# A transformer tower with three expert layers: the router keeps a table of rows for each tile, and results go back in token order

## The chip, the cores and the metric

The kernel runs on one core of a Trainium2 chip. The metric is the device time of one execution, in microseconds (us). Three executions of the kernel before took 1542.08, 1545.52 and 1546.46 us, so its median is 1545.52 us.

## The reference, cut to what matters

The input is 16 images, cut into 1024 tokens of 192 float32 numbers. The tokens go through patch embedding and four layers of attention (or a mixer) and feed-forward. In the first three layers the feed-forward is a mixture of experts; this is the part that the change touches. For layer l, with x the normed tokens:

```
logits = x @ gate                     # 1024 x E
prob   = softmax(logits)
picks  = the C experts of highest prob    # C = 3 (one is the shared expert of its own), 2, 2
y      = sum over the picks of gate_value * expert(x)
h      = h + y                        # and a bias weighted by the gates in layers 0 and 1
```

Layer 0 (called m0) has 16 experts of 192 to 384 to 192 with a norm between, and a shared expert that all tokens use; layer 1 (m1) has 16 experts of 192 to 768 to 192; layer 2 (m2) has 32 experts of four products (192, 512, 512, 64, 192). All in float32. After them come the mixer and a last layer of splines (kan), which the change leaves alone.

## The kernel before, in words

Each layer is a row of stages, and each stage is a block: all engines finish it before any starts the next. For an expert layer there are three, and a stage ahead that ends in a norm.

**The norm ahead** (class Norm, L150 to L277) leaves the normed tokens in T.xn, 8 tiles of 128 tokens, and makes the router's logits.

**The router** (route_stage, L876 to L1041). VectorE works out for each of a token's C picks a slot: the experts' rows stand one expert behind the other, each padded to whole tiles of 128 rows. TensorE helps with two products for the ranks (L920, L921). With the slots known (L999), GpSimd scatters the tokens' rows to DRAM, into slots_x, by 8 x C indirect DMAs of 128 rows (L1038), 24 in m0 and 16 in m1 and m2, and waits until all have landed. Meanwhile VectorE makes expert_of (L1001 to L1011: which expert a tile belongs to, and how many rounds of four tiles are used); SyncE waits for it and loads the weights of the first four tiles (load_first, L870: 8, 12 and 16 DMAs). VectorE ends with the gates, L1013 to L1028. In m0 the router's engines also do the shared expert (shared_expert, L1433): TensorE's first layer before the rank products, its second layer after them, VectorE's norm (L1498 to L1509) after the gates.

**The expert loop** (expert_loop, L1172, with pipelined, L1130). The work is in rounds of U = 4 tiles, two pairs to a round. A turn is one pass over the list of steps of an engine, each step with a lag: in turn q a step of lag 1 works on pair q - 1. In m0 TensorE's turn is turn_h (lag 2), layer1 (1), turn_x (0), layer2 (2); VectorE's is moments (1), copy_x (0), normalise (1), copy_y (2); GpSimd's is inverse_root (1) and store_y (2). Two rounds are written out, the others are a loop in hardware with a test whether the round is used. m0 runs 8 rounds, m1 6, m2 9. SyncE loads a tile's 128 rows from slots_x by a plain DMA (load_x, L1189) and weights by the expert's number (L867). GpSimd stores a tile's results by a plain DMA to slots_y (L1234), one after the other without a wait between.

**The combine stage** (combine_stage, L1044). GpSimd gathers the results of each token tile and pick from slots_y by indirect DMAs (L1092), 24, 16 and 16 of them, and between them does the norm's power (L215, L221). VectorE first adds the bias products (L1114, m0 and m1), then for each of 8 tiles C multiply-adds (L1120), and a norm.

```
for t in range(NT):
    for k in range(m.C):
        pool.indirect_dma_start(y[:, t, k, :], None, T.slots_y,
            bass.IndirectOffsetOnAxis(m.slots[:, k, t:t + 1], 0)).then_inc(m.s_gathered[t], 16)
```

At the start, in attention0_stage (L300), SyncE fills both DRAM buffers with zeros.

## Time and profile before

| | us |
|---|---|
| median of three executions | 1545.52 |
| the profiled execution, its own time | 1543.13 |
| its span | 1541.4 |
| TensorE busy, share of the span | 80% |
| VectorE, ScalarE, GpSimd busy | 42%, 29%, 18% |
| TensorE's mean granted clock, of full speed | 0.836 |

The profile is of one execution. TensorE is called PE there, its weight load PEld, VectorE DVE, ScalarE ACT, GpSimd POOL, SyncE SP. Times in it count from the span's start. The granted clock is 0.5 where TensorE runs at 1.2 GHz, and 1 where it runs at 2.4 GHz. "Idle before" names what ended an engine's wait.

### The profile page before, as it was taken

The page shows a single profiled execution, that of the slowest core. Times are in us where ns is not written, and L with a number is a line of the kernel's source. Part 1 is how long each engine was busy: PE and PEld are TensorE (multiplying, and loading weights), DVE is VectorE, ACT ScalarE, POOL GpSimd, SP SyncE. Part 2 cuts the span into 40 slices and gives each one's busy share as a digit, 9 for nine tenths or more (in the row PEclk, how much of TensorE's full clock was granted, in tenths as well). Part 3 has the DMA queues.
Part 4 walks back from the last instruction along what each step waited for, and adds up shares of the span by engine and source line. Part 5 has one row for each costly group of instructions (what it writes and reads, how often), then busy time and mean ns, then how long its engine had stood idle before and what let it go on. Part 6 is the DMA issues. An engine that isn't in the chain of part 4 may idle for free. (4 is left out here: it accounts for less than half of the span.)

```text
span 1541.4 us, 22843 instructions
## 1 busy us (share of the span) xinstructions
PE 1226.7 (80%) x7280; PEld 952.2 (62%) x7280; DVE 653.2 (42%) x1682; ACT 449.7 (29%) x1059; POOL 276.3 (18%) x363
## 2 busy tenths in 40 slices
PE   6856996386299848816999999087689799999998
PEld 5634664176199716716889899034466344469998
DVE  3452553555111244441111111359343744569990
ACT  1323442042133213202323323033232423245430
POOL 1133333521411142130000000531211000000000
PEclk8866998566599855557999999588589899999999
DMA  7732882100589420035867884103100222212121
GB/s 236 222 104 88 253 261 85 46 2 1 179 259 309 161 67 1 1 119 163 274 229 256 270 273 171 46 3 62 20 1 0 109 82 82 75 62 83 62 82 42
DMA packets 86457, 186.63 MB, mean 121 GB/s; under 512 B 17895, under 2 KB 50251, under 8 KB 80110
## 3 DMA queue, kind: packets, MB, share of 16 engines
q1 hardware_dynamic: 76158, 164.04, 33.8%
q0 software_dynamic: 9792, 20.07, 4.0%
q10 hardware_dynamic: 432, 1.57, 0.3%
q8 instruction: 41, 0.67, 0.2%
q14 instruction: 34, 0.28, 0.1%
HBM read 159.25 MB, written 26.39 MB: 120 GB/s over the span
## 5 line engine op out<-in xcount | busy, mean ns | idle before, releaser
L2247 PE MATMUL ps<-kan_basis,kan_w 128*128 128x512 f32 x384 | 166.9, 598 | 8.9 <-DVE kan_basis L2227 8.9
L2255 PEld LDWEIGHTS ps<-kan_w,kan_basis 128*128 128x128 f32 x1024 | 166.4, 190 | 1.0 <-issue 1.0
L2255 PE MATMUL ps<-kan_w,kan_basis 128*128 128x192 f32 x1024 | 166.8, 326 | 0.3 <-PE ps L2255 0.3
L1377 PE MATMUL ps<-m_h,m2e_w 128*128 128x128 f32 x1152 | 134.3, 278 | 8.1 <-issue 7.4
L2227 DVE SCALAR_TENSOR_TENSOR kan_basis<-kan_knot,kan_spline 128x1024 f32<-128x1024 f32 (+1 forms) x112 | 106.9, 989 | 76.3 <-PE ps L2247 72.0
L1377 PEld LDWEIGHTS ps<-m_h,m2e_w 128*128 128x128 f32 x1152 | 132.4, 194 | 10.5 <-issue 9.4
L2247 PEld LDWEIGHTS ps<-kan_basis,kan_w 128*128 128x128 f32 x384 | 73.6, 192 | 101.7 <-issue 101.5
L1218 DVE COPY m2e_xsT<-ps 128x128 f32<-128x128 f32 x36 | 10.2, 283 | 181.1 <-PE ps L1207 181.1
L1407 ACT ACTIVATE m_h<-ps,m2e_w 128x128 f32<-128x128 f32 x144 | 41.2, 368 | 140.7 <-PE ps L1377 140.7
L236 PE MATMUL ps<-consts,xn 128*96 128x128 f32 x96 | 27.9, 398 | 60.3 <-DVE xn L200 60.3
L1038 POOL DMA_INDIRECT slots_x_out<-xn,m_slots x56 | 56.4, 1007 | 79.2 <-DVE m_slots L999 63.1
L2164 ACT ACTIVATE kan_near<-kan_dist 128x1024 f32<-128x1024 f32 (+1 forms) x28 | 24.5, 876 | 140.9 <-DVE kan_dist L2198 140.9
L215 POOL TENSOR_TENSOR n_rstd<-n_var,power 128x1 f32<-128x1 f32 x64 | 37.5, 590 | 152.9 <-DVE n_var L187 152.5
L1234 POOL DMA_DIRECT2D slots_y_out<-m2e_y x36 | 19.5, 543 | 252.3 <-DVE m2e_y L1229 249.2
L1331 ACT ACTIVATE m_h<-ps,m1e_w 128x128 f32<-128x128 f32 x144 | 38.5, 400 | 70.9 <-PE ps L1282 70.9
L236 PEld LDWEIGHTS ps<-consts,xn 128*96 128x96 f32 x96 | 12.5, 179 | 72.1 <-DVE xn L200 69.0
L269 ACT ACTIVATE x<-ps 96x256 f32<-96x256 f32 x48 | 18.2, 380 | 121.6 <-PE ps L236 121.5
L1400 ACT ACTIVATE m_h<-ps,m2e_w 128x128 f32<-128x128 f32 x144 | 39.2, 383 | 37.8 <-PE ps L1282 37.8
L1572 ACT ACTIVATE m_hT<-ps,m0e_w 128x128 f32<-128x128 f32 x96 | 35.3, 461 | 46.1 <-PE ps L1547 46.1
L1323 PE MATMUL ps<-m1e_w,m_h 128*128 128x192 f32 x288 | 48.7, 326 | 0.0
L1323 PEld LDWEIGHTS ps<-m1e_w,m_h 128*128 128x128 f32 x288 | 46.5, 190 | 0.1
L1277 PE MATMUL ps<-m1e_xsT,m1e_w 128*128 128x128 f32 x288 | 37.7, 292 | 4.0 <-ACT m_h L1331 2.8
(460 smaller groups left out, 2298.1 us busy)
## 6 DMA issues: line engine op xcount, KB each, us to landing
m2e_w<-in_e_w SPq DMA_DIRECT2D x36, 1154.0 KB, 7.6
m1e_w<-in_e_w SPq DMA_DIRECT2D x24, 576.0 KB, 5.4
kan_w<-in_kan_w SPq DMA_DIRECT2D x12, 1024.0 KB, 4.9
kan_w<-in_kan_w SPq DMA_DIRECT2D x16, 768.0 KB, 4.2
m0e_w<-in_e_w SPq DMA_DIRECT2D x32, 336.0 KB, 3.9
m0e_w<-in_e_w SPq DMA_DIRECT2D x32, 291.0 KB, 3.5
m1e_w<-in_e_w SPq DMA_DIRECT2D x24, 387.0 KB, 5.2
m2e_w<-in_e_w SPq DMA_DIRECT2D x36, 258.0 KB, 2.9
```

The costliest lines, as they stand in the source:

```text
L215: pool.tensor_tensor(self.rstd[:, t:t + 1], self.var[:, t:t + 1], power, ALU.pow).then_inc(self.s_rstd, 1)
L236: mm = pe.transpose(T.ps[0:DC, bank, col + c * P:col + (c + 1) * P], src[:, t, c * DC:(c + 1) * DC], T.ident)
L1038: pool.indirect_dma_start(T.slots_x, bass.IndirectOffsetOnAxis(m.slots[:, k, t:t + 1], 0), T.xn[:, t, :], None).then_inc(m.s_scattered, 16)
L1277: pe.matmul(out(u, j), w1[:, u, j * P:(j + 1) * P], xsT[:, u, 0, :], start=starts_bank(j), stop=False)
L1323: mm = pe.matmul(out, h1[:, u, j * P:(j + 1) * P], w2[:, u, j * D:(j + 1) * D], start=(j == 0), stop=(j == FC - 1))
L1331: act.activation(h1[:, u, j * P:(j + 1) * P], layer1_out(u, j), ACT.Gelu, bias=w1[:, u, F + j:F + j + 1]).then_inc(s_g, 1)
L1377: mm = pe.matmul(out, w23[:, u, k * F + j * P:k * F + (j + 1) * P], h1[:, u, k * P:(k + 1) * P], start=(k == 0), stop=(k == FC - 1))
L1400: act.activation(h1[:, u, j * P:(j + 1) * P], layer1_out(u, j), ACT.Gelu, bias=w1[:, u, F + j:F + j + 1]).then_inc(s_g1, 1)
L1407: act.activation(h2[:, u, j * P:(j + 1) * P], T.ps[:, 4 * (u % 2) + 2, j * P:(j + 1) * P], ACT.Gelu, bias=w23[:, u, B2 + j:B2 + j + 1]).th ...
L2227: dve.scalar_tensor_tensor(basis[:, b % RING, 0:n], knot[:, u, 0:n], ROUND + k, spline[:, u, 0:n], ALU.is_equal, ALU.mult).then_inc(s_basi ...
L2247: mm = pe.matmul(T.ps[:, 4 * half + j, :], w[:, i % WRING, k * HID + j * P:k * HID + (j + 1) * P], basis[:, b % RING, 0:HALF], start=start ...
L2255: mm = pe.matmul(T.ps[:, 4 * half + t, 0:D], basis[:, b % RING, c * HALF + t * P:c * HALF + (t + 1) * P], w[:, i % WRING, (2 * k + c) * D: ...
```

## The change

- The DRAM buffers are now rows_x, 1025 rows in token order (row 0 is zeros), and rows_y, 4 x 1025 rows: a token's result for pick k is row stride * (token + 1) + k, with stride 4 in m0 and 2 in m1 and m2.
- The norm ahead stores T.xn to rows_x by two plain DMAs of SyncE.
- The router scatters nothing. VectorE makes two sets of 0/1 matrices, and TensorE multiplies them (8 x C products of 128 x 128 by 128 x tiles, tiles = 40, 32, 48), which gives row_of: for each slot the row of rows_y, and by a division token_of. VectorE waits for them before the gates.
- In the expert loop GpSimd gathers each tile's rows by an indirect DMA and stores the results by another. Each store first waits until the store before it has landed. The list of GpSimd is load, store, load, store, for the two tiles of a pair. All steps but the load get one turn more of lag, three rounds are written out instead of two, and VectorE copies the two columns of the table for each tile.
- The combine stage loads the results with 8 plain DMAs of SyncE, and GpSimd keeps the powers alone.

```diff
@@ -242,6 +244,14 @@
...
+    def store_rows(self, sp):
+
+        for half in range(2):
+            tiles = slice(half * NT // 2, (half + 1) * NT // 2)
+            sp.wait_ge(self.s_xn, tiles.stop)
+            sp.dma_start(self.T.rows_x[1:, :].rearrange("(t p) d -> p t d", p=P)[:, tiles, :], self.T.xn[:, tiles, :]
+                         ).then_inc(self.route.s_rows, 16)
...
@@ -297,10 +307,11 @@
...
-                for slots in (T.slots_x, T.slots_y):
-                    sp.dma_start(slots.rearrange("(n p) d -> p n d", p=P),
-                                 T.zeros[:, :].unsqueeze(1).to_broadcast([P, slots.shape[0] // P, D])
-                                 ).then_inc(T.s_cleared, 16)
+                sp.dma_start(T.rows_x[0:1, :], T.zeros[0:1, :]).then_inc(T.s_cleared, 16)
+                sp.dma_start(T.rows_y[0:4, :], T.zeros[0:4, :]).then_inc(T.s_cleared, 16)
+                sp.dma_start(T.rows_y[4:, :].rearrange("(n p) d -> p n d", p=P),
+                             T.zeros[:, :].unsqueeze(1).to_broadcast([P, 4 * NT, D])).then_inc(T.s_cleared, 16)
+                norm.store_rows(sp)
...
@@ -871,6 +892,13 @@
...
+
+
+def whole_part(chain, dve, out, numbers, unit):
+
+    chain(dve.tensor_scalar(out, numbers, 1.0 / unit, 0.5 / unit - 0.5, ALU.mult, ALU.add))
+    chain(dve.tensor_scalar(out, out, ROUND, None, ALU.add))
+    chain(dve.tensor_scalar(out, out, ROUND, None, ALU.subtract))
 
 
 def route_stage(nc, T, m, weights, meanwhile=None):
@@ -920,6 +954,13 @@
...
+                pe.wait_ge(s_rt, 1)
+                for n in range(C * NT):
+                    if n % NT == 0:
+                        pe.wait_ge(s_wi, n // NT + 1)
+                    mm = pe.matmul(T.ps[:, 0, 0:m.tiles], is_within[:, n, :], row_in_tile[:, n, :],
+                                   start=(n == 0), stop=(n == C * NT - 1))
+                mm.then_inc(s_row, 1)
                 if meanwhile:
                     meanwhile["pe"](pe)
...
@@ -936,6 +977,8 @@
...
                 sp.wait_ge(s_map, 1)
                 weights.load_first(sp)
+                sp.wait_ge(m.s_rows, 32)
+                sp.wait_ge(T.s_cleared, 48)
...
@@ -994,9 +1037,25 @@
...
-                chain(dve.tensor_reduce(slot_f[:, :, :].rearrange("p c t -> p (c t)"),
-                                        slot_of[:, :, :, :].rearrange("p c t e -> p (c t) e"), AX_X, ALU.add))
-                dve.tensor_copy(m.slots[:, :, :], slot_f[:, :, :]).then_inc(s_sl, 1)
+                chain(dve.tensor_reduce(slot_f[:, :], slot_of[:, :, :, :].rearrange("p c t e -> p (c t) e"),
+                                        AX_X, ALU.add))
+
+                whole_part(chain, dve, tile_at[:, :], slot_f[:, :], P)
+                chain(dve.scalar_tensor_tensor(within[:, :], tile_at[:, :], -float(P), slot_f[:, :],
+                                               ALU.mult, ALU.add))
+                in_tiles = [P, C * NT, m.tiles]
+                chain(dve.tensor_tensor(
+                    row_in_tile[:, :, :], T.consts[:, C_IOTA:C_IOTA + m.tiles].unsqueeze(1).to_broadcast(in_tiles),
+                    tile_at[:, :].unsqueeze(2).to_broadcast(in_tiles), ALU.is_equal))
+                dve.tensor_tensor(row_in_tile[:, :, :], row_in_tile[:, :, :],
+                                  T.consts[:, m.col:m.col + C * NT].unsqueeze(2).to_broadcast(in_tiles),
+                                  ALU.mult).then_inc(s_rt, 1)
+                for k in range(C):
+                    part = slice(k * NT, (k + 1) * NT)
+                    dve.tensor_tensor(is_within[:, part, :],
+                                      T.consts[:, C_IOTA:C_IOTA + P].unsqueeze(1).to_broadcast([P, NT, P]),
+                                      within[:, part].unsqueeze(2).to_broadcast([P, NT, P]),
+                                      ALU.is_equal).then_inc(s_wi, 1)
...
@@ -1009,6 +1068,12 @@
...
                 dve.tensor_copy(m.expert_of[:, :], map_f[:, :]).then_inc(s_map, 1)
+
+                dve.wait_ge(s_row, 1)
+                chain(dve.tensor_copy(row_f[:, :], T.ps[:, 0, 0:m.tiles]))
+                whole_part(chain, dve, part_f[:, :], row_f[:, :], m.stride)
+                dve.tensor_copy(m.row_of[:, :], row_f[:, :])
+                chain(dve.tensor_copy(m.token_of[:, :], part_f[:, :]))
 
                 for k in range(K):
                     chain(dve.tensor_copy(m.gate[:, k, :], best[:, :, k]))
@@ -1029,17 +1094,6 @@
...
-            @block.gpsimd
-            def _(pool):
-                pool.wait_ge(s_sl, 1)
-                pool.wait_ge(T.s_cleared, 32)
-                for t in range(NT):
-                    for k in range(C):
-                        pool.indirect_dma_start(
-                            T.slots_x, bass.IndirectOffsetOnAxis(m.slots[:, k, t:t + 1], 0),
-                            T.xn[:, t, :], None).then_inc(m.s_scattered, 16)
-                pool.wait_ge(m.s_scattered, 16 * NT * C)
...
@@ -1053,11 +1107,13 @@
...
-            if bias is not None:
-
-                @block.sync
-                def _(sp):
-                    sp.dma_start(b[:, :], bias).then_inc(s_b, 16)
+            @block.sync
+            def _(sp):
+                rows = T.rows_y[m.stride:m.stride * (N_TOK + 1), :].rearrange("(t p k) d -> p t k d", p=P, k=m.stride)
+                for t in range(NT):
+                    sp.dma_start(y[:, t, :, :], rows[:, t, 0:m.C, :]).then_inc(m.s_gathered[t], 16)
+                    if t == 0 and bias is not None:
+                        sp.dma_start(b[:, :], bias).then_inc(s_b, 16)
...
@@ -1088,10 +1144,6 @@
             @block.gpsimd
             def _(pool):
                 for t in range(NT):
-                    for k in range(m.C):
-                        pool.indirect_dma_start(
-                            y[:, t, k, :], None, T.slots_y,
-                            bass.IndirectOffsetOnAxis(m.slots[:, k, t:t + 1], 0)).then_inc(m.s_gathered[t], 16)
                     if t >= 3:
                         norm.pool(pool, t - 3)
                     if t >= 6:
@@ -1115,7 +1167,7 @@
...
-                    dve.wait_ge(m.s_gathered[t], 16 * m.C)
+                    dve.wait_ge(m.s_gathered[t], 16)
                     for k in range(m.C):
...
@@ -1124,7 +1176,7 @@
...
 
 U = 4
-LAG = 2
+LAG = 3
 
 
 def pipelined(eng, m, steps, at_end=None):
@@ -1144,10 +1196,10 @@
...
-    for i in range(2):
+    for i in range(3):
         for q in range(2):
             turn(i, q, first_pair=-2 * i)
-    with eng.Fori(2, rounds) as i:
+    with eng.Fori(3, rounds) as i:
         with eng.If(i < used):
...
@@ -1181,16 +1237,24 @@
...
-        def load_x(sp, at, tiles):
+        x_at, y_at = sb("x_at", [P, U], U32), sb("y_at", [P, U], U32)
...
+        def load_x(pool, at, tiles):
             for u in tiles:
                 if not at.first:
-                    sp.wait_ge(s_tp, at.after(u, back=U))
-                sp.dma_start(x[:, u, :], T.slots_x[bass.ds(at.i * (U * P) + u * P, P), :]).then_inc(s_x[u], 16)
+                    pool.wait_ge(s_tp, at.after(u, back=U))
+                wait_alone(pool, s_xi, at.after(u), s_waited)
+                pool.indirect_dma_start(x[:, u, :], None, T.rows_x, bass.IndirectOffsetOnAxis(x_at[:, u:u + 1], 0)
+                                        ).then_inc(s_x[u], 16)
+
+        def place_x(dve, at, tiles):
+            for u in tiles:
+                if not at.first:
+                    dve.wait_ge(s_x[u], 16 * at.i)
+                dve.tensor_copy(x_at[:, u:u + 1], m.token_of[:, bass.ds(at.i * U + u, 1)]).then_inc(s_xi, 1)
...
@@ -1226,23 +1290,31 @@
...
                     dve.wait_ge(s_out[u], 16 * at.i)
+                dve.tensor_copy(y_at[:, u:u + 1], m.row_of[:, bass.ds(at.i * U + u, 1)])
                 dve.tensor_copy(y[:, u, :], T.ps[:, 4 * (u % 2) + 3, 0:D]).then_inc(s_y, 1)
 
         def store_y(pool, at, tiles):
             for u in tiles:
-                pool.wait_ge(s_y, at.after(u))
-                pool.dma_start(T.slots_y[bass.ds(at.i * (U * P) + u * P, P), :], y[:, u, :]).then_inc(s_out[u], 16)
+                if u > 0:
+                    pool.wait_ge(s_out[u - 1], 16 * (at.i + 1))
+                elif not at.first:
+                    pool.wait_ge(s_out[U - 1], 16 * at.i)
+                wait_alone(pool, s_y, at.after(u), s_waited)
+                pool.indirect_dma_start(T.rows_y, bass.IndirectOffsetOnAxis(y_at[:, u:u + 1], 0), y[:, u, :], None
+                                        ).then_inc(s_out[u], 16)
...
+                 place_x=place_x, turn_x=turn_x, copy_x=copy_x, copy_y=copy_y,
+                 x_in_y_out=[(0, one_of(0, load_x)), (LAG, one_of(0, store_y)),
+                             (0, one_of(1, load_x)), (LAG, one_of(1, store_y))])
...
-                loads = [(0, load_x)] + [(0, load_w(n, *steps["layer1_done"])) for n in range(first)]
+                loads = [(0, load_w(n, *steps["layer1_done"])) for n in range(first)]
                 pipelined(sp, m, loads + [(1, load_w(n, s_ymm)) for n in range(first, len(weights.bufs))])
...
@@ -1331,8 +1403,8 @@
...
-        return {"pe": [(1, layer1), (0, S["turn_x"]), (2, layer2)], "act": [(1, gelu)],
-                "dve": [(0, S["copy_x"]), (2, S["copy_y"])], "pool": [(2, S["store_y"])],
+        return {"pe": [(2, layer1), (1, S["turn_x"]), (3, layer2)], "act": [(2, gelu)],
+                "dve": [(0, S["place_x"]), (1, S["copy_x"]), (3, S["copy_y"])], "pool": S["x_in_y_out"],
...
@@ -1599,10 +1672,10 @@
...
-        return {"pe": [(2, turn_h), (1, layer1), (0, S["turn_x"]), (2, layer2)],
-                "act": [(2, scale_h), (1, gelu)],
-                "dve": [(1, moments), (0, S["copy_x"]), (1, normalise), (2, S["copy_y"])],
-                "pool": [(1, inverse_root), (2, S["store_y"])], "dve_first": dve_first, "late_weights": 1,
+        return {"pe": [(3, turn_h), (2, layer1), (1, S["turn_x"]), (3, layer2)],
+                "act": [(3, scale_h), (2, gelu)],
+                "dve": [(0, S["place_x"]), (2, moments), (1, S["copy_x"]), (2, normalise), (3, S["copy_y"])],
+                "pool": [(2, inverse_root)] + S["x_in_y_out"], "dve_first": dve_first, "late_weights": 1,
                 "layer1_done": (s_1, 1)}
...
@@ -2304,18 +2377,19 @@
...
-        slots = max(m.tiles for m in (T.m0, T.m1, T.m2)) * P
-        T.slots_x = nc.dram_tensor("slots_x_out", (slots, D), F32, kind="Internal").ap()
-        T.slots_y = nc.dram_tensor("slots_y_out", (slots, D), F32, kind="Internal").ap()
+        T.rows_x = nc.dram_tensor("rows_x_out", (N_TOK + 1, D), F32, kind="Internal").ap()
+        T.rows_y = nc.dram_tensor("rows_y_out", (4 * (N_TOK + 1), D), F32, kind="Internal").ap()
...
-            m.s_scattered, = sems(nc, ctx, m.name, "scattered")
+            m.s_rows, = sems(nc, ctx, m.name, "rows_stored")
...
-            m.slots = sb(f"{m.name}_slots", [P, m.C, NT], U32)
+            m.token_of = sb(f"{m.name}_token_of", [P, m.tiles], U32)
+            m.row_of = sb(f"{m.name}_row_of", [P, m.tiles], U32)
...
```

The lists of m2 get the same lag and the same new steps. The 0/1 matrices and the constants (stride * (token + 1) + k) take new columns of the constants.

## Rows read from the trace of the kernel before

**Rows 1.** Busy time by stretch: the expert loops and combine stages.

```profile
core 0: us, PE busy (x) PEld busy (x) DVE busy (x) ACT busy (x) POOL busy (x), PEclk, DMA share, GB/s
135.30:257.90 122.60, 103.99 (x480) 73.61 (x480) 59.53 (x194) 50.73 (x129) 36.86 (x64) 0.92 0.67 198
257.90:300.30 42.40, 12.36 (x40) 7.79 (x40) 20.19 (x64) 4.21 (x10) 28.11 (x32) 0.50 0.21 57
410.80:533.30 122.50, 109.50 (x912) 104.89 (x913) 20.23 (x72) 39.83 (x145) 13.06 (x24) 0.95 0.72 232
533.30:564.30 31.00, 12.36 (x40) 7.78 (x40) 18.38 (x57) 4.21 (x10) 20.03 (x24) 0.50 0.19 51
702.80:977.40 274.60, 250.66 (x2160) 232.72 (x2160) 43.04 (x145) 81.66 (x289) 19.52 (x36) 0.95 0.66 218
977.40:1010.40 33.00, 4.85 (x16) 2.05 (x16) 17.68 (x72) 4.73 (x16) 24.31 (x32) 0.50 0.18 48
```

**Rows 2.** Timeline of the first and third combine stages, VectorE: start, duration, what.

```profile
265.43 0.36 DVE L1114 TENSOR_TENSOR h<-ps,h 128x192 f32<-128x192 f32 x1 [0.28 <-PE ps L1074]
...
294.94 1.33 DVE L1120 SCALAR_TENSOR_TENSOR h<-m0c_y,m_gate,h 128x192 f32<-128x192 f32 x3 [0.72 <-DMA m0c_y<-slots_y_out,m_slots]
...
1001.61 0.87 DVE L1120 SCALAR_TENSOR_TENSOR h<-m2c_y,m_gate,h 128x192 f32<-128x192 f32 x2
```

**Rows 3.** Timeline of the first router, GpSimd and VectorE.

```profile
100.22 1.48 POOL L1038 DMA_INDIRECT slots_x_out<-xn,m_slots  x1 [27.47 <-DVE m_slots L999]
...
126.60 0.36 DVE L1512 TENSOR_TENSOR h<-ps,h 128x192 f32<-128x192 f32 x1 [1.15 <-PE ps L1475]
...
130.31 0.96 POOL L1038 DMA_INDIRECT slots_x_out<-xn,m_slots  x1 [0.30 <-issue]
```

**Rows 4.** Timeline of the second router, queues of SyncE and GpSimd.

```profile
387.80 0.34 SPq L867 DMA_DIRECT2D m1e_w<-in_e_w  x1
...
401.31 0.34 SPq L867 DMA_DIRECT2D m1e_w<-in_e_w  x1
...
404.42 0.96 POOL L1038 DMA_INDIRECT slots_x_out<-xn,m_slots  x1 [0.30 <-issue]
```

**Rows 5.** Timeline, prices: two VectorE instructions and a small product, which is two passes.

```profile
104.61 0.17 DVE L1028 TENSOR_SCALAR m_gates<-m_gates 128x8 f32<-128x8 f32 x1
...
533.32 1.76 DVE L1109 TENSOR_TENSOR h<-h,xn 128x1536 f32<-128x1536 f32 x1 [6.63 <-PEq L1240]
...
77.30 0.59 PE L252 MATMUL ps<-e_gate,x 97*128 97x16 f32 x2
...
77.72 0.59 PE L253 MATMUL ps<-e_gate,x 96*128 96x16 f32 x2
```

**Rows 6.** Timeline of the start of the second expert loop.

```profile
410.81 3.75 SPq L1193 DMA_DIRECT2D m1e_x<-slots_x_out  x6
...
412.79 0.47 PE L1206 MATMUL ps<-consts,m1e_x 128*128 128x128 f32 x1 [31.72 <-DMA m1e_x<-slots_x_out]
```

**Rows 7.** Timeline of the first expert loop, one turn, GpSimd and VectorE.

```profile
202.46 1.16 POOL L1234 DMA_DIRECT2D slots_y_out<-m0e_y  x2 [1.44 <-DVE m0e_y L1229]
...
206.29 1.19 POOL L1596 TENSOR_TENSOR m_rstd<-m_mv,m_power 128x1 f32<-128x1 f32 x2 [2.68 <-DVE m_mv L1585]
...
207.92 0.61 DVE L1229 COPY m0e_y<-ps 128x192 f32<-128x192 f32 x2
...
208.94 1.22 POOL L1234 DMA_DIRECT2D slots_y_out<-m0e_y  x2 [1.45 <-DVE m0e_y L1229]
```

**Rows 8.** Timeline, the last store of the second expert loop.

```profile
527.35 0.54 POOL L1234 DMA_DIRECT2D slots_y_out<-m1e_y  x1 [1.41 <-DVE m1e_y L1229]
```

**Rows 9.** DMA issues: first and second loop, second router, first combine; KB, median us to landing.

```profile
slots_y_out<-m0e_y POOLq DMA_DIRECT2D x14, 96.0 KB, 3.2
...
slots_y_out<-m1e_y POOLq DMA_DIRECT2D x24, 96.0 KB, 4.4
...
slots_x_out<-xn,m_slots POOLq DMA_INDIRECT x16, 5.2
...
m0c_y<-slots_y_out,m_slots POOLq DMA_INDIRECT x24, 2.7
```

50 lines of the change are left out of this document (36 added, 14 removed).

## The prediction

> **What bounds the kernel now.** First the busy time by stretch [rows 1]. In the three expert loops TensorE is busy 104.0 of 122.6, 109.5 of 122.5 and 250.7 of 274.6 us: it sets their pace, and GpSimd works 36.9, 13.1 and 19.5 us beside it. In the three combine stages TensorE is nearly idle (12.4 of 42.4 us), and GpSimd is busy 28.1, 20.0 and 24.3 us with indirect DMAs and powers: there the gathers set the pace. The timeline of the routers comes second: in m0's, GpSimd issues its 24th scatter at 130.31 [rows 3], the shared expert's last instruction on VectorE stands at 126.60, and the stage ends at 135.3. In m1's the last scatter goes out at 404.42 [rows 4], SyncE's last weight load at 401.31, the end is at 410.8. So GpSimd is on the path in routers and combine stages, and off it in the loops. The change takes its work out of the former and puts more into the latter. What bounds the rest (attention, mixer, splines) isn't touched.
>
> **1. Combine stages: a gain.** GpSimd's 24, 16 and 16 gathers go, SyncE issues 8 plain loads, and VectorE becomes the bound. In m0 its last bias sum ends at 265.43 + 0.36 = 265.8 [rows 2]; I add 0.5, as the bias is now loaded behind the first rows. The eight tiles cost VectorE (20.19 - 8 x 0.36) / 8 = 2.16 us [rows 1, 2], 2.3 with the gaps of chained steps. The last tile then starts at 266.3 + 7 x 2.3 = 282.4, against 294.94 [rows 2]: -12.5. In m1 the sums end the same 7.9 after the stage's start, at 541.7 with the 0.5; a tile costs (18.38 - 1.76 - 2.88) / 8 = 1.72 [rows 1, 5], 1.85 with gaps; the last starts at 554.7, and 5.4 behind it (as in m0, 300.3 - 294.94) the stage ends at 560.1, not 564.3: -4.2. In m2 the first load lands some 2.4 after the start, at 979.8 (2.0 from issue to first use [rows 6]); 17.68 / 8 = 2.2, with gaps 2.45; the last tile starts at 997.0, not 1001.61: -4.6. Sum **-21.3**, between -17 (gaps twice as long) and -23.
>
> **2. Routers.** The scatters go (24 x 1.27 us in m0, by the spacing of 0.96 + 0.30 [rows 3]), and with them the wait for their landing. VectorE gets matrices: 1.76 us for 1536 numbers a lane [rows 5] is 1.15 ns a number. In m0 two instructions of 24 x 40 = 960 (1.1 each), three of 1024 (1.17), and some ten small chained ones (0.17 and a gap, 0.2 each [rows 5]). Four of the small ones come ahead of the matrices, six behind the products. TensorE gets 24 products of a full 128-column weight load; the nearest row is a product of two passes, starting 0.42 apart [rows 5], taken at the lower clock; at full clock half. Products can start at 99.8 + 0.8 + 2.2 + 1.2 = 104.0. TensorE has idled since its rank products, so most run at the lower clock: 24 x 0.42 = 10 gives 114, half gives VectorE's own bound, 108.8. I take 112.5; six small steps later the gates start at 113.7, not 102.3: +11.4. The shared expert's norm is queued behind on VectorE and its second layer behind that on TensorE, so 126.60 + 0.36 becomes 138.4, and with 1.4 for the block's end 139.8, against 135.3: **+4.5** (bounds +1.3 and +6.5). The scatters hid this; the new cover is none. In m1 the map comes 0.8 + 2 x 0.6 + 2 x 1.17 = 4.4 later, and with it the 12 weight loads, (401.31 - 387.80) / 11 = 1.23 each [rows 4]: SyncE ends at 406.1, the stage at 407.5, not 410.8: **-3.3**. In m2 16 loads of 1.23 take as long as 16 scatters, and the map is 4.9 later: **+1**. The stores of xn by SyncE stand in the norm's stage beside TensorE's logits, and the zero fill gets smaller: both at nothing; if a store were late, only SyncE's wait at the router's end, tens of us on, would see it.
>
> **3. Start of each loop.** Now a plain load is used 2.0 us after its issue [rows 6]. A gather lands 2.7 after its issue [rows 9], waits first for VectorE's copy of the table (about 0.5 to 1), and the second tile's comes 1.27 later. **+2.6** each, +7.8 in all (bounds 4 and 12). The deeper lag adds no work, only empty turns.
>
> **4. The pace of m0's loop.** A turn takes 208.94 - 202.46 = 6.48 us now [rows 7]. With the change a circle closes over GpSimd: result copied by VectorE (0.30, then 0.7 until GpSimd's store [rows 7]), store issued (1.27), the next gather (lands L later), transpose 0.3, copy_x 0.4, two normalise 1.0 (VectorE's list has copy_x ahead of normalise), copy_y 0.36: 4.1 + L. GpSimd's own list gives the same: powers 1.2 [rows 7], a gather 1.3, a store until landed L + 0.3, another 1.3: 4.1 + L. The trace has no indirect DMA in a loop, so L is bounded: 2.7 for the gathers of a quiet stage, 3.2 for plain stores in this loop, 5.2 for scatters beside m1's weight loads, where plain stores in the loop take 4.4 [rows 9]. The indirect one is 0.8 more than the plain one there; half of it on 3.2, as the others' load eases when the turn grows, is 3.6. So 7.7 a turn, +1.2 over 13 turns (16 pairs less filling and draining): **+15.6**, from +4 (2.7) to +26 (4.4).
>
> A first scatter took 1.48 us instead of 0.96, beside a long VectorE instruction [rows 3]. The Trainium skill, SBUF — State Buffer, section "SBUF: two separate sides", says that a GpSimd DMA's descriptors wait while VectorE holds the port pair that the two share. By that rule each of the four indirect DMAs of a turn could be some tenths dearer; the range has room for it.
>
> **5. The pace of m1's loop.** A turn is about 109.5 / 12 = 9.1 us, 8.8 without the first at the lower clock. Two stores must land one after the other: 2 (L + 0.3). With 4.4 that is 9.4, with 5.2 11.0, with 3.6 it is hidden. I take the nearest row, the same transfer in the same loop, 4.4: +0.6 over 11 turns, **+7** (0 to +20). In m2 a turn has 250.7 / 18 = 13.9 and two stores need at most 11: nothing, and if that cover fails it is m1's case.
>
> **6. The ends of the loops.** The last four stores leave no more side by side. In m1 four results come 1.95 apart, the last store at 527.35 [rows 8]; 3.0 apart (2.7 + 0.3) it goes at 530.7: +3.3. In m0 the four come closer together, by the same working +5; in m2 only the second of a pair waits, +2.4. **+10.7** (6 to 14).
>
> **Sum.** -21.3 + 2.2 + 7.8 + 15.6 + 7 + 10.7 = **+22**. The profiled execution took 1543.1 us, 2.4 below the median of 1545.5; so 1565 on its terms, 1567 on the median's. I say **1566**.
>
> **The rivals.** (a) *The loops keep their pace: faster.* It decides in m0 at L = 2.4, in m1 at 4.1: below these TensorE stays the bound, and the serial stores hide. For it: GpSimd is 70% idle in m0's loop, and quiet DMAs land in 2.7. Against: 4.4 and 5.2 beside weights [rows 9]. With +2 left in m0, 0 in m1 and ends of +7: -21.3 + 2.2 + 6 + 2 + 7 = -4 to -8, so 1539. The Trainium skill, DMA: Bandwidth & Descriptors, section "Anatomy of one DMA", gives a DMA of GpSimd's path 2.0 us and bytes / 436 GB/s, here 2.2 us, which would put both loops on this side; the rows of the loops stand above it. Chance 0.2. (b) *Stores as slow as beside the router's weight loads*, 4.4 in m0 and 5.2 in m1: +26 and +20 in place of 15.6 and 7, so 1589. Chance 0.17. (c) *The change doesn't do in the combine stages what it says*: the 8 loads, each three or two rows of 768 bytes a partition, arrive no faster than three gathers of 1.27 did, 3.8 us a tile in m0; the 21 shrink to 8: 1579. For it nothing but their size, against it the 200 GB/s and more in the loops. Chance 0.05.
>
> **How the numbers follow.** My forecast has 0.58, the others 0.2, 0.17 and 0.05. 1566 is the likeliest case. Its own bounds, not all at one end, reach from 1550 to 1584. The range leaves out the tails of (a) and (b): 1538 to 1592. About 0.3% (4.6 us) is what a measurement can tell from no change: faster than 1540.9 is most of (a), 0.16; within it the rest of (a) and the low edge of the forecast, 0.11; slower 0.73.
>
> **What would show it.** In the profile after: combine stages of about 30, 27 and 29 us with VectorE without waits; a first router some 5 us longer, with VectorE waiting for products and the shared expert later; the second shorter. In m0's loop turns of 7.7 us, TensorE waiting for gathered rows or for normalise, GpSimd waiting for its own store's landing; in m1's 9.4; in m2's 13.9 as before. Wrong it would be if m0's turn stayed at 6.5 (then L is small or the circle isn't closed), or if VectorE waited for loads in the combine stages.

## The result, and the profile after

The changed kernel takes 1606.6 us (median of 4 runs, 1602.3 to 1611.4) against 1544.7 us (4 runs) for the kernel before beside it: a ratio of 1.040, 95% interval 1.037 to 1.044. The forecast was 1566 us, and 1592 was the end of its range. It is slower, as forecast, and by nearly three times as much.

The profiled execution took 1602.3 us, with a span of 1600.2 us. Busy time by stretch in its trace, with the borders of the same stages as in [rows 1]; the columns are start and end, length, busy time of TensorE, its weight loads, VectorE, ScalarE and GpSimd, the granted clock of TensorE, DMA share and GB/s. The lines are the router, the loop and the combine stage of m0, the combine stage of m1, and router, loop and combine stage of m2.

```profile
core 0: us, PE busy (x) PEld busy (x) DVE busy (x) ACT busy (x) POOL busy (x), PEclk, DMA share, GB/s
76.50:138.55 62.05, 39.09 (x156) 31.35 (x156) 31.77 (x116) 16.16 (x36) 0.00 (x0) 0.66 0.17 52
138.55:314.74 176.19, 118.54 (x480) 89.18 (x480) 66.93 (x258) 50.73 (x129) 83.01 (x96) 0.81 0.49 138
314.74:344.30 29.56, 12.42 (x40) 7.78 (x40) 19.43 (x64) 4.21 (x10) 4.97 (x8) 0.50 0.25 81
...
604.20:628.80 24.60, 12.42 (x40) 7.82 (x40) 17.84 (x57) 4.21 (x10) 4.96 (x8) 0.50 0.20 65
...
724.00:768.10 44.10, 10.26 (x42) 9.08 (x41) 21.96 (x75) 0.42 (x1) 0.00 (x0) 0.50 0.37 119
768.10:1049.10 281.00, 250.45 (x2160) 232.79 (x2160) 48.76 (x217) 81.61 (x289) 70.45 (x72) 0.94 0.67 217
1049.10:1072.70 23.60, 4.85 (x16) 2.05 (x16) 16.76 (x72) 4.74 (x16) 8.92 (x16) 0.50 0.21 67
```

The router and the loop of m1, in the same view:

```profile
415.40:447.70 32.30, 8.23 (x36) 7.83 (x36) 16.38 (x73) 0.31 (x1) 0.00 (x0) 0.50 0.39 117
447.70:604.20 156.50, 116.54 (x912) 109.58 (x912) 24.65 (x120) 39.84 (x145) 46.91 (x48) 0.87 0.62 188
```

Against before, the three combine stages give 12.8, 6.4 and 9.4 us, 28.6 in all. The routers cost 5.2, -4.0 and 0.6, so 1.8 (before, 56.8, 36.3 and 43.5 us between the same marks). The loops of m0, m1 and m2 cost 53.6, 34.0 and 6.4 us, 94.0 in all. The stages that the change hardly touches come out 8.4 shorter together; they differ by a few us among traces of kernels in which they are the same, so nothing is read from that. -28.6 + 1.8 + 94.0 - 8.4 = 58.8, the difference of the two spans (1600.2 less 1541.4). So the question is what happens in the loops of m0 and m1.

A turn of m0's loop, GpSimd's list in the timeline (start, duration, engine, line, operation, and in brackets the idle time before it and what ended it); it takes the place of the turn in [rows 7]:

```profile
213.52 1.00 POOL L1303 DMA_INDIRECT rows_y_out<-m0e_y,m0e_y_at  x1 [0.94 <-DVE m0e_y L1294]
214.82 0.97 POOL L1250 DMA_INDIRECT m0e_x<-rows_x_out,m0e_x_at  x1 [0.30 <-issue]
218.36 0.99 POOL L1303 DMA_INDIRECT rows_y_out<-m0e_y,m0e_y_at  x1 [2.57 <-DMA rows_y_out<-m0e_y,m0e_y_at]
219.38 1.14 POOL L1669 TENSOR_TENSOR m_rstd<-m_mv,m_power 128x1 f32<-128x1 f32 x2
220.66 1.02 POOL L1250 DMA_INDIRECT m0e_x<-rows_x_out,m0e_x_at  x1
222.46 1.00 POOL L1303 DMA_INDIRECT rows_y_out<-m0e_y,m0e_y_at  x1 [0.78 <-DVE m0e_x_at L1257]
```

The other half of the same turn, TensorE and VectorE:

```profile
218.49 0.42 PE L1274 MATMUL ps<-consts,m0e_x 128*96 128x128 f32 x2 [0.72 <-DMA m0e_x<-rows_x_out,m0e_x_at]
...
218.77 2.22 PE L1631 MATMUL ps<-m0e_w,m_hT 128*128 128x192 f32 x12
219.09 0.74 DVE L1285 COPY m0e_xsT<-ps 96x256 f32<-96x256 f32 x2
220.00 1.05 DVE L1663 TENSOR_SCALAR m_gn<-m_g,m_mv,m_rstd 128x384 f32<-128x384 f32 x2 [0.17 <-POOL m_rstd L1669]
220.97 0.14 DVE L1293 COPY m0e_y_at<-m_row_of 128x1 uint32 x1
221.03 0.34 DVE L1294 COPY m0e_y<-ps 128x192 f32<-128x192 f32 x1
```

Two things can be read from these twelve lines. First, **the serial stores** (theory S below): ahead of the store at 218.36 GpSimd had been idle for 2.57 us, until the one of 213.52 had landed (at 217.48), and the powers and the next gather stand behind it in GpSimd's list. Second, **the circle** (theory C): the gather of the pair's second tile goes out at 214.82, behind the first store; its rows are transposed at 218.49, 3.67 later; their copy, the two normalise and then the copy of the next result follow in VectorE's list, layer 2 in TensorE's; that result is copied at 221.03 and stored at 222.46. The sum of the waits over eleven turns of m0 (engine, what waited, for what, us in total, times, longest) shows both:

```profile
POOL rows_y_out L1303 <- DMA rows_y_out<-m0e_y,m0e_y_at: 31.5, 13, 3.0
...
PE ps L1274 <- DMA m0e_x<-rows_x_out,m0e_x_at: 24.1, 14, 3.7
```

The landing is waited for about once a turn, not twice. The second store of each pair starts 0.84 to 0.89 us after the first one's landing. The first store of a pair starts 0.81 or 0.82 us after VectorE has copied its result in nine of eleven turns (at 213.52, for instance): it waits for the result. Once round the circle, as a mean of ten turns, is 1.30 us from the first store to the gather, 4.28 to the transposes, 2.60 to the copy of the result, 0.35 for that copy and 0.87 to the next first store: 9.40, the whole turn.

TensorE does the same 480 products as before, but they are busy for 118.5 us and not 104.0, at a mean granted clock of 0.81 and not 0.92: in most of the middle turns the granted clock is at its lower level for a part, and there the products take longer. Layer 2 (twelve products, 2.22 us in this turn) took 3.55 us at 210.41, behind a wait of 2.08 us for rows, with a mean granted clock of 0.58 from 212 to 215.

From here on the loops are compared by two numbers that are easy to take from any of the traces: from the start of the first transpose of rows to the start of the last store, and the mean turn, between the starts of stores in the middle of the loop (m0: fifth to 25th, divided by 10; m1: third to 17th, by 7).

### The profile page after: what moved, and what is told of

Its sections match the earlier page's. It is cut to its first block and busy times, and to the rows that moved or that the text cites. A ratio compares the mean times of both kernels' runs of the same rounds, so it can differ in the third digit from the quotient of the medians.

```text
span 1600.2 us, 23171 instructions
## 1 busy us (share of the span) xinstructions
PE 1267.3 (79%) x7392; PEld 992.3 (62%) x7392; DVE 686.7 (43%) x1906; ACT 448.7 (28%) x1059; POOL 297.2 (19%) x343
## 5 line engine op out<-in xcount | busy, mean ns | idle before, releaser
L1303 POOL DMA_INDIRECT rows_y_out<-m2e_y,m2e_y_at x36 | 35.5, 987 | 180.7 <-DVE m2e_y L1294 75.0
L1395 PE MATMUL ps<-m1e_w,m_h 128*128 128x192 f32 x288 | 53.3, 346 | 0.0
L1395 PEld LDWEIGHTS ps<-m1e_w,m_h 128*128 128x128 f32 x288 | 50.8, 204 | 0.6 <-issue 0.2
L1631 PE MATMUL ps<-m0e_w,m_hT 128*128 128x192 f32 x192 | 49.6, 428 | 0.7 <-ACT m_hT L1645 0.7
L1250 POOL DMA_INDIRECT m2e_x<-rows_x_out,m2e_x_at x36 | 34.9, 970 | 67.8 <-DVE m2e_x_at L1257 57.8
L1250 POOL DMA_INDIRECT m0e_x<-rows_x_out,m0e_x_at x32 | 32.8, 1024 | 77.7 <-DVE m0e_x_at L1257 70.7
```

The source lines that it names most:

```text
L1250: pool.indirect_dma_start(x[:, u, :], None, T.rows_x, bass.IndirectOffsetOnAxis(x_at[:, u:u + 1], 0)).then_inc(s_x[u], 16)
L1303: pool.indirect_dma_start(T.rows_y, bass.IndirectOffsetOnAxis(y_at[:, u:u + 1], 0), y[:, u, :], None).then_inc(s_out[u], 16)
L1395: mm = pe.matmul(out, h1[:, u, j * P:(j + 1) * P], w2[:, u, j * D:(j + 1) * D], start=(j == 0), stop=(j == FC - 1))
L1631: mm = pe.matmul(out, hT[:, u, j * P:(j + 1) * P], w2[:, u, j * D:(j + 1) * D], start=(j == 0), stop=(j == FC - 1))
```

## The experiments

Each ran beside the kernel before on the same chip. us is the median, the ratio is to the kernel before. In the order of the sections below:

```
                            us      ratio (95%)            m0 loop, turn   m1 loop, turn   m2 loop
before (traced)                                            113.8   6.46    114.6   8.79    261
the changed kernel          1606.6  1.040 (1.037-1.044)    160.2   9.41    142.0  11.15    263
e1_stores_free              1586.5  1.027 (1.023-1.031)    156.2   9.71    133.5  11.09    262
e2_loads_first              1605.1  1.041 (1.037-1.045)    156.4   9.32    137.9  10.83    265
e3_both                     1545.6  1.001 (0.999-1.003)    126.0   7.41    121.0   9.73    262
e4_before_deeper_lag        1540.7  0.999 (0.997-1.001)    113.8   6.51    115.2   8.79    262
e6_before_serial_stores     1571.9  1.019 (1.015-1.023)    132.6   7.72    124.3  10.37    264
e5_turn_x_last              1551.6  1.005 (1.003-1.007)    124.5   7.17    131.6  10.43    258
e7_gathers_ahead_of_powers  1552.8  1.006 (1.004-1.008)    131.1   7.85    122.0   9.72    261
e9_plain_rows_free_stores   1515.7  0.982 (0.979-0.984)    113.1   6.47    119.4   9.49    261
e8_norm_ahead_of_rows       1602.4  1.039 (1.035-1.043)    158.7   9.56    147.8  11.78    264
e10_m2_alone_by_row         1535.5  0.995 (0.993-0.997)    114.6   6.51    113.9   8.77    264
e11_m2_by_row_turn_last     1535.3  0.994 (0.992-0.996)    113.9   6.51    113.6   8.77    259
e12_before_turn_last_in_m2  1536.3  0.996 (0.994-0.997)    114.7   6.51    114.3   8.80    256
```

### Two causes, taken away alone and together

e1 removes the waits between stores:

```diff
-                if u > 0:
-                    pool.wait_ge(s_out[u - 1], 16 * (at.i + 1))
-                elif not at.first:
-                    pool.wait_ge(s_out[U - 1], 16 * at.i)
...
-                pool.indirect_dma_start(T.rows_y, ...
+                pool.indirect_dma_start(T.rows_y_of[u], ...
```

> Each of the four tiles of a round stores into a result tensor of its own, so that no store waits for another's landing; the combine stages read the first tensor alone, so the sum of three quarters of the results is left out. All else is the changed kernel. Theory S (the serial stores alone hold the turns, 2 x 4.7 = 9.4 us): m0's turn falls from 9.4 to about 7, m1's from 11.15 to about 9, in all -50: 1550 to 1560. Rival C (a circle holds them: store of the pair's first result, 1.3 us later the gather of the pair's second tile, 4 us until its rows are there, its transposes ahead of layer 2 in TensorE's list, layer 2, copy, next store, about 9 us in m0 and 11 in m1): little changes, 1590 to 1605.

e2 reorders GpSimd's list alone:

```diff
-                 x_in_y_out=[(0, one_of(0, load_x)), (LAG, one_of(0, store_y)),
-                             (0, one_of(1, load_x)), (LAG, one_of(1, store_y))])
+                 x_in_y_out=[(0, load_x), (LAG, store_y)])
```

> GpSimd's list of a turn has both gathers ahead of both stores; the stores stay serial. Theory C (the circle): TensorE no longer waits for gathered rows in m1, whose turn falls from 11.15 to about 9.5 (-18 over 11 turns), while m0's stays at the serial stores' 9.4 (0 to -5): 1580 to 1588. Theory S: nothing changes in either loop, 1600 to 1607.

> Both edits together: stores into four tensors (three quarters of the results left out of the sum) and gathers ahead of stores. If the circle and the serial stores are all that the loops lost, m0's turn comes to 6.5 to 7 and m1's to 8.9, as before the change: 1600 - 50 to 60, so 1540 to 1553, most of it more than the two single edits' gains added. If indirect DMAs cost the loops in another way (GpSimd's time of 6.4 us a turn, a shared port, TensorE's clock), m0's turn stays over 7.5: above 1565.

Alone, the edits give 20 and 2 us; together 61, and the kernel is level with the one before. In m0 the turn hardly moves with either (9.41 to 9.71 and 9.32; what e1 gains in m0 is at the loop's end) and falls to 7.41 with both. So neither theory was right alone (e1's total lies in neither range), and each cause hides the other: with the stores free the circle holds the turn, with the circle open GpSimd's list with one serial store in it does. The waits of m0's middle turns name what is left each time; with free stores it is the gathered rows:

```profile
PE ps L1274 <- DMA m0e_x<-rows_x_out,m0e_x_at: 27.4, 11, 3.8
POOL rows_y_out L1299 <- DVE m0e_y L1294: 26.4, 10, 4.2
```

With gathers first these waits are gone, and the serial stores reach TensorE by another way, through the powers that stand behind them in GpSimd's list (store, then rstd, then gn, then TensorE):

```profile
POOL rows_y_out L1303 <- DMA rows_y_out<-m0e_y,m0e_y_at: 33.1, 10, 4.6
...
DVE m_gn L1662 <- POOL m_rstd L1668: 20.3, 9, 3.2
PE ps L1619 <- DVE m_gn L1662: 18.2, 10, 3.1
```

But that is one landing a turn, and theory S has two. The other half of e2's turn in m0 is GpSimd's own work without a wait: store, two powers, two gathers, from 215.19 to 220.07.

```profile
215.19 0.99 POOL L1303 DMA_INDIRECT rows_y_out<-m0e_y,m0e_y_at  x1 [3.44 <-DMA rows_y_out<-m0e_y,m0e_y_at]
216.19 1.13 POOL L1668 TENSOR_TENSOR m_rstd<-m_mv,m_power 128x1 f32<-128x1 f32 x2
217.47 1.03 POOL L1250 DMA_INDIRECT m0e_x<-rows_x_out,m0e_x_at  x1
218.81 0.96 POOL L1250 DMA_INDIRECT m0e_x<-rows_x_out,m0e_x_at  x1 [0.30 <-DVE m0e_y L1294]
220.07 1.00 POOL L1303 DMA_INDIRECT rows_y_out<-m0e_y,m0e_y_at  x1 [0.31 <-issue]
```

The mean is 4.3 us from first to second store of a pair and 5.0 from the second to the next first one. So theory S's 2 x 4.7 = 9.4 met m0's turn by luck.

In m1 theory C expected the reordering to bring the turn from 11.15 to 9.5; it came to 10.83, near theory S, and there nearly every store does wait for the landing ahead of it. Theory S expected free stores to bring it to 9; it stayed at 11.09, as the circle has it. With both edits six of m1's seven middle turns take 8.7 to 8.9 us, as before the change, and one takes 15.7: the mean of 9.73 is that one stall.

### The deeper pipeline alone

In the kernel before (and likewise in m0 and m2):

```diff
-LAG = 2
+LAG = 3
-    for i in range(2):
+    for i in range(3):
...
-    with eng.Fori(2, rounds) as i:
+    with eng.Fori(3, rounds) as i:
...
-        return {"pe": [(1, layer1), (0, S["turn_x"]), (2, layer2)], "act": [(1, gelu)],
+        return {"pe": [(2, layer1), (1, S["turn_x"]), (3, layer2)], "act": [(2, gelu)],
```

> The kernel before with the deeper pipeline alone: three rounds written out, the rows turned one turn after their load and all later steps one turn later. Every theory: 0 to +4 us on 1545 (one more turn to drain in each of three loops at most, against earlier loads). If the deeper lag itself cost some of the loops' time: +10 or more.

It costs nothing, in any loop or at its end.

### The serial stores alone

```diff
             for u in tiles:
+                if u > 0:
+                    pool.wait_ge(s_out[u - 1], 16 * (at.i + 1))
+                elif not at.first:
+                    pool.wait_ge(s_out[U - 1], 16 * at.i)
                 pool.wait_ge(s_y, at.after(u))
                 pool.dma_start(T.slots_y[...
```

> The kernel before with one edit: each plain store of the expert loops waits for the landing of the store ahead of it. If the serial wait costs by itself, without an indirect DMA or a circle, two stores a turn take 2 x (3.2 + 0.8) = 8.0 us in m0 (now 6.48, +1.5 over 13 turns) and 2 x (4.4 + 0.8) = 10.4 in m1 (now 8.9, +1.5 over 12), and the ends of the loops some +8: 1543 + 40 = 1575 to 1590. If serial stores only hurt in company with the gathers in GpSimd's list: under 1555.

29 us (1.9%) from four waits, with plain DMAs and nothing gathered in the loop: m0's turn 6.46 to 7.72, m1's 8.79 to 10.37. That is a little under the 8.0 expected in m0, as expected in m1, and below the expected range in total (1575 to 1590): m1's loop lost 9.7 us and not 18, since its last seven stores went out 2.6 us apart, with landings of 1.9. A stretch of GpSimd's timeline in m0; all but a few stores begin 0.65 to 0.77 us after the one ahead has landed, so here two landings a turn do set the pace:

```profile
195.06 0.58 POOL L1238 DMA_DIRECT2D slots_y_out<-m0e_y  x1 [2.56 <-DMA slots_y_out<-m0e_y]
199.39 0.54 POOL L1238 DMA_DIRECT2D slots_y_out<-m0e_y  x1 [3.74 <-DMA slots_y_out<-m0e_y]
200.10 1.11 POOL L1600 TENSOR_TENSOR m_rstd<-m_mv,m_power 128x1 f32<-128x1 f32 x2 [0.17 <-issue]
203.45 0.58 POOL L1238 DMA_DIRECT2D slots_y_out<-m0e_y  x1 [2.24 <-DMA slots_y_out<-m0e_y]
206.13 0.54 POOL L1238 DMA_DIRECT2D slots_y_out<-m0e_y  x1 [2.10 <-DMA slots_y_out<-m0e_y]
```

### Where the circle runs

With free stores and GpSimd's list as in the change, the rows' transposes go to the end of TensorE's turn and their copies to the end of VectorE's, in all three loops:

```diff
-        return {"pe": [(3, turn_h), (2, layer1), (1, S["turn_x"]), (3, layer2)],
+        return {"pe": [(3, turn_h), (2, layer1), (3, layer2), (1, S["turn_x"])],
-                "dve": [..., (2, moments), (1, S["copy_x"]), (2, normalise), (3, S["copy_y"])],
+                "dve": [..., (2, moments), (2, normalise), (3, S["copy_y"]), (1, S["copy_x"])],
```

> Stores into four tensors as in the run with free stores (three quarters of the results left out of the sum), GpSimd's list as in the changed kernel (a gather behind the pair's first store), but the transposes of the gathered rows stand last in TensorE's turn, behind layer 2, and their copies last in VectorE's. If the circle runs through these two places (results wait for rows that were asked for only after the last result was stored), it is opened here too: the loops come near those of the run with both edits (126 and 121 us from first transpose to last store, against 156 and 133.5 with free stores alone), total 1545 to 1560. If the circle is closed by GpSimd's list alone, whatever TensorE's order: no gain over 1586.

35 us less than with free stores alone. m0's turn falls from 9.71 to 7.17, with GpSimd's list untouched: the circle does run through the place of the transposes ahead of layer 2. In m1 TensorE no longer waits for rows either, but its turn is 10.43 and not the 9.73 of e3, for a good part since layer 1 now follows the transposes directly and waits for their copies:

```profile
PE ps L1345 <- DVE m1e_xsT L1283: 9.3, 8, 1.4
```

### What is left of the loops' loss

> As the run with both edits (free stores, gathers ahead of stores, three quarters of the results left out), and in m0 the gathers also stand ahead of the two powers in GpSimd's turn. What m0's loop still loses there (126 against 113.8 us, turns of 7.4) is waiting for rows, 1 to 2 us a turn: if the powers' wait for VectorE's moments is what delays the gathers, the turn falls to 6.6 to 6.8 and the total to 1535 to 1541. If GpSimd's own time (6.4 a turn) or late powers hold it, m0's turn stays at 7.2 or more, 1544 or over.

```diff
-                "pool": [(2, inverse_root)] + S["x_in_y_out"],
+                "pool": S["x_in_y_out"][:1] + [(2, inverse_root)] + S["x_in_y_out"][1:],
```

This theory fell: m0's turn grew from 7.41 to 7.85. The gathers keep the powers waiting instead. VectorE's variances are there at 201.4 (L1653), GpSimd is at its second gather until 202.63, and TensorE stands 1.64 us for the normalised rows:

```profile
201.13 0.27 DVE L1653 TENSOR_SCALAR m_mv<-m_mv 128x1 f32<-128x1 f32 x2
201.67 0.96 POOL L1250 DMA_INDIRECT m0e_x<-rows_x_out,m0e_x_at  x1 [0.30 <-issue]
202.65 1.14 POOL L1664 TENSOR_TENSOR m_rstd<-m_mv,m_power 128x1 f32<-128x1 f32 x2
203.27 1.02 DVE L1658 TENSOR_SCALAR m_gn<-m_g,m_mv,m_rstd 128x384 f32<-128x384 f32 x2 [1.17 <-POOL m_rstd L1664]
...
203.81 1.09 PE L1615 MATMUL ps<-consts,m_gn 128*128 128x128 f32 x6 [1.64 <-DVE m_gn L1658]
```

GpSimd's own work in a turn is 1.14 + 4 x 1.3 = 6.3 us (the powers, and an issue of 1.0 with 0.3 behind it for each DMA), where the turn before was 6.5: it is late for one or for the other. e9 takes the gathers out of its list, and with them VectorE's copies of the gathers' columns:

```diff
+                sp.dma_start(x[:, u, :], T.rows_x[1 + u * P:1 + (u + 1) * P, :]).then_inc(s_x[u], 16)
...
+                 x_in_y_out=[(LAG, store_y)])
```

> The changed kernel with free stores (four tensors) and, in place of the gathers, plain loads of rows issued by SyncE, as before the change; the rows are those of fixed tokens and the results go to fixed rows, so neither the choice of tokens nor the sum is computed. GpSimd has the powers and the indirect stores alone. If what the run with both edits still lost against the kernel before (12 us in m0's loop, 6 in m1's) belongs to the gathers in GpSimd's list, the loops come to 114 to 116 each and the total to 1522 to 1530. If indirect stores by themselves cost it: m0's loop stays over 120, total above 1533.

The kernel that ran has one tensor for the results and not four as expected above, with no wait between the stores; its results are not the reference's.

m0's loop is back at 113.1 us and a turn of 6.47, with the indirect stores still in it. The total, 1515.7, is below the expected range. Beside the 13 us of m0's loop, the end of each loop is shorter: from the last store to the first load of the combine stage 7.0, 6.6 and 8.0 us, against 10.3, 9.1 and 11.5 in e3. The last stores land 2.3 us after their issue here and 2.7 and 2.9 in e3 (m0 and m2), so landing is only a small part of that. What the rest is stays open; it goes with the gathers being in GpSimd's and VectorE's code, not with the lag (e4). m1's mean turn stays at 9.49, 0.7 over before, but again six of seven turns take 8.7 to 8.9 us, and one, at the same place as in e3, takes 14.1. In it TensorE stands for 3.7 us, until 0.16 us after a load of weights has landed (issued at 458.17, landed at 463.53), and the products behind are slower (4.33 us, 2.84 the turn before); the profile itself names no releaser:

```profile
463.69 4.33 PE L1352 MATMUL ps<-m1e_xsT,m1e_w 128*128 128x128 f32 x24 [3.69 <-issue]
```

Before, TensorE was busy for 62.0 of 62.0 us in the middle of this loop (442 to 504), with the DMAs at 306 GB/s. Why one turn stalls, and whether the indirect stores make the weights late there, was not tried by itself.

### The router

VectorE's wait for the products and the six steps behind it move after the gates, and in m0 after the shared expert's norm (rows() holds them):

```diff
-                dve.wait_ge(s_row, 1)
-                chain(dve.tensor_copy(row_f[:, :], T.ps[:, 0, 0:m.tiles]))
...
                 if meanwhile:
-                    meanwhile["dve"](dve)
+                    meanwhile["dve"](dve, rows)
+                else:
+                    rows()
...
                               ALU.subtract, ALU.mult).then_inc(s_n, 1)
+        rows()
         for t in range(NT):
             dve.wait_ge(s_2, t + 1)
```

> The changed kernel, whole, with VectorE's list in the routers in another order: the wait for the products and the six steps behind it stand after the gates, in m0's router also after the shared expert's norm. m0's router loses the 5.9 us for which VectorE waited: 62.0 to about 56, total 1600 to 1602. If TensorE's products (10.4 us, the shared expert's second layer behind them) are the limit and not VectorE's wait: no more than -2.

From the first step of m0's router to the first transpose it takes 60.5 us, not 67.2: the norm now runs beside the products. But the total, 1602.4 with a ratio of 1.039, can't be told from 1.040; in its trace m1's loop took 147.8 and not 142.0. The edit does what it says in its stage; that it makes the kernel faster isn't shown.

### A version that is faster

The combine stage's gain comes at little cost only where the loop has room. m2's loop has, with some 14.4 us a turn. e10 makes the change in m2 alone; m0 and m1 keep the lines of before beside it:

```diff
+BY_ROW = ("m2",)
...
+        self.by_row = name in BY_ROW
...
+                             (0, one_of(1, load_x)), (LAG, one_of(1, store_y))] if m.by_row
+                 else [(LAG, store_y_plain)])
```

e11 adds to it, and e12 to e4:

```diff
-        return {"pe": [(3, layer2), (2, layer1), (1, S["turn_x"]), (3, layer34)],
+        return {"pe": [(3, layer2), (2, layer1), (3, layer34), (1, S["turn_x"])],
-                "dve": [..., (1, S["copy_x"]), (3, add_b3), (3, S["copy_y"])],
+                "dve": [..., (3, add_b3), (3, S["copy_y"]), (1, S["copy_x"])],
```

> The change in m2 alone; m0 and m1 keep scatters, plain transfers and gathers, with the deeper lag. By the stages of the changed kernel's trace m2 gains 9.3 in its combine stage and loses 3.2 in the router and the loop's start and 2.3 in the loop: 1543 - 4 = 1539 (1535 to 1542). If the gain of a short combine stage were given back elsewhere: 1543 or more.

> As the change in m2 alone, and in m2's loop the transposes of the rows and their copies stand last in TensorE's and VectorE's turn. In the run of that order m2's loop took 258.1 against 261.6 us, so 3.5 less than with m2 alone: 1535.5. If that difference was an accident of one trace: the same as m2 alone.

> The kernel before with the deeper lag (which alone changed nothing) and the same order in m2's loop, rows' transposes and copies last. If the order's 3.5 us are its own and not the gathers': 1539 to 1540, loop of m2 257. If it only helps where rows come late by GpSimd: 1543.

e10 takes 1535.5 us, 0.5% less than the kernel before (0.3 to 0.7%). In its trace it is 27.0 us from m2's last store to the end of the last tile's sum, 35.8 before. e12 is faster too, at 1536.3, with nothing of the change but the deeper lag and another order in m2's loop (256 us against 262 in e4); this wasn't foreseen to that extent. In all three traces with that order (e5, e11, e12) every second turn of m2 takes 14.0 us, where the others have 14.5. Together, in e11, they give no more than each alone (1535.3), though m2's loop is 5.2 shorter than in e10's trace, so that the order's gain isn't confirmed on top of the other.

## Why the prediction was right or wrong

**The combine stages (step 1): right in mechanism, too small in m1 and m2.** -28.6 against -21.3. VectorE sets the pace, with no wait for loads:

```profile
336.39 1.32 DVE L1172 SCALAR_TENSOR_TENSOR h<-m0c_y,m_gate,h 128x192 f32<-128x192 f32 x3
337.74 0.36 DVE L167 BATCH_NORM_STATS2 n_stats<-h 128x6 f32<-128x192 f32 x1
...
338.57 1.32 DVE L1172 SCALAR_TENSOR_TENSOR h<-m0c_y,m_gate,h 128x192 f32<-128x192 f32 x3
```

A tile takes 2.18 us in m0 (2.3 forecast), 1.73 in m1 (1.85) and 2.15 in m2 (2.45), less for the first tiles, which have no norm to finish yet (1.44 in m2). From the first tile to the last it is 12.2 us in m2, where the forecast has 7 x 2.45 = 17.2. The gaps added for chained steps were not there: chained instructions start a little before the one ahead ends in the records (337.74 + 0.36 is past the next start, 338.02).

**The routers (step 2): right**, +1.8 against +2.2, with m0 at +5.2 (+4.5 forecast), m1 -4.0 (-3.3), m2 +0.6 (+1). The 24 products took 10.4 us, 0.43 each, the price taken for the lower clock, and VectorE waited 5.92 for them:

```profile
101.82 10.43 PE L961 MATMUL ps<-m0r_row_in_tile,m0r_is_within 128*128 128x40 f32 x48 [8.40 <-DVE m0r_is_within L1055]
112.28 0.20 DVE L1073 COPY m0r_row_f<-ps 128x40 f32<-128x40 f32 x1 [5.92 <-PE ps L961]
```

**The loops' starts (step 3): low**, +10.9 against +7.8: the first transpose comes 5.7, 5.5 and 6.7 us after the stage's border, against 2.3, 2.0 and 2.7. The first gather waits for four table copies and leaves 2.9 us after the border in m0.

**m0's pace (step 4): this is the step that failed, by its size.** 2.95 us a turn and not 1.2; over m0's turns together +39 and not +15.6. The circle went through the right engines, and it is the whole turn (9.40 of 9.41). The forecast gave it 4.1 + 3.6 = 7.7. (Its terms as listed make 4.3, with VectorE's copy of the result in them twice; 4.0 with that copy once.) Two terms were too small. From the gather to the transposes it is 4.28 us and not 3.6: L had been estimated from plain stores and scatters. The stores' median is 3.9 in m0's middle turns (the first line below), but the L of the circle is that of gathers, and they land after 4.2. From the transposes to the copy of the result it is 2.60 us and not 0.3 + 0.4 + 1.0 = 1.7: 0.6 go by until VectorE starts (218.49 to 219.09), and it copies both tiles, 0.74. The rest is small: 0.87 and not 0.7 between copy and store. GpSimd's own list, the other path, was low too. A second store starts at L + 0.85 and not L + 0.3, 4.8 us after the first, and then issue, powers, normalise and copy take 4.6 until the next first one. The forecast had 4.1 + L for two closed paths and took it for both; both are 9.4, and e1 to e3 show that taking away either one leaves a turn of 9.3 to 9.7.

**m1's pace (step 5): the same failure.** 11.15 and not 9.4; +22 and not +7. L for the stores was 4.4 forecast and 4.3 measured (the second line), but a pair of serial stores takes 10.8 (e2; 10.4 with plain ones, e6), since each starts 0.84 to 0.91 us after the landing ahead of it, where the forecast had 0.3. And the circle, which step 5 didn't price for m1 at all, takes 11.1 (e1), with gathers that land after 5.0 us at the median.

```profile
DMA to landing us min/median/max: 3.6/3.9/4.4
```

```profile
DMA to landing us min/median/max: 2.5/4.3/5.6
```

By the figures of the Trainium skill, DMA: Bandwidth & Descriptors, section "Anatomy of one DMA", such a DMA takes 2.2 us, an estimate that rival (a) names. The trace has 2.3 for a store at the end of m0's loop (301.26), 3.1 for the last ones of m1, and 3.9 in m0's middle turns: the figure agrees with the first alone.

**m2's pace: right** in that nothing was added: 14.5 a turn before, 14.4 after (13.9 forecast for both). **The loops' ends (step 6): too small**, 22.3 against 10.7. The last four stores of m0, m1 and m2 are 6.1, 5.7 and 2.8 us further apart (forecast 5, 3.3 and 2.4), and 7.7 is the longer way from the last store to the next stage's first instruction (10.3, 9.0 and 11.5 us against 6.5, 5.9 and 10.7), which was not foreseen and whose cause stays open.

**The rivals.** (a) is refuted for the change as made, but it was the right question: without serial stores and without gathers in GpSimd's list (e9) m0's loop keeps its pace and m1's all but one turn of it, and the kernel, which computes with fixed tokens there, is 27 us faster than before. (b) had the right side, but its price is not what was missing: stores landed after 3.9 and 4.3 us and not 4.4 and 5.2, gathers after 4.2 and 5.0, and with these L the sums of steps 4 and 5 still fall short of 9.4 and 11.1. (c) is refuted. The range failed since its bounds varied L alone: what stands beside L in a turn was too small (5.2 and not 4.1 in m0's circle, 0.85 and not 0.3 behind each landing), and the ends of the loops with it.

**The shared port.** The gathers that GpSimd issued beside VectorE's normalise took 1.46 and 1.48 us twice (at 211.12 and 238.18); the others of the loop took 0.95 to 1.03, the first one 1.18. The Trainium skill, SBUF — State Buffer, "SBUF: two separate sides", has the descriptors of such a DMA wait while VectorE holds the shared port pair. The two slow ones fit that, but the gathers at 181.56 and 200.84 also stood beside two normalise and took 1.03 and 1.02, so the cause isn't shown. It was two of 32 gathers of m0's loop, and it doesn't enter the sum.

## What to carry to other kernels

Draw every closed path of a pipelined loop through the engines' lists before pricing one: here two paths of the same length held the turn, so removing either gave 20 us at most and removing both 61. Price each hop of such a path from a trace, the waits of one engine for another too: in m0's circle the hops beside the landing came to 5.2 us, and the forecast had 4.1. A DMA that must land before the next may start costs its issue-to-landing time plus 0.7 (plain) to 0.9 us (indirect), and what is queued behind the wait on its engine pays too; four such waits alone made this kernel 1.9% slower. Look at single turns before explaining a mean: m1's last 0.7 to 0.9 us a turn were one stall. Before giving an engine's list twice the work, compare it with the turn: at 6.3 us of 6.5 GpSimd was late for whichever step came second.

## What the runs showed of the hardware

- Where TensorE waited more, its granted clock was lower and the same work took longer: the same 480 products were busy for 104.0 us at 0.94 (before), 106.5 at 0.92 (e3), 117.8 at 0.84 (e1) and 118.5 at 0.84 (the changed kernel), each from the first transpose to the last store.
- An indirect DMA of 128 rows of 768 bytes took GpSimd 0.95 to 1.03 us and the next one started 0.3 later; a plain store took 0.54 to 0.58. Landing was 3.9 us against 3.3 (e6) for plain ones in m0's loop, 2.3 to 3.1 against 1.9 at the loops' ends. After a landing the next store began 0.84 to 0.89 us later, a plain one 0.65 to 0.77.
- Indirect stores whose padding slots all go to one row landed in 4.0 us at the median (e3, m0), stores to distinct rows in 3.7 (e9): by these two runs, which differ in more than that, the repeated row is no great cost.
